# One attention stage on one core: norms from two scalars, 7 cumulative matmuls, weighing on GpSimd

**Profile.** One profiled execution on the slowest core, in us unless ns is written; L12 is line 12 of the kernel. 1 busy time (PEld: TensorE's weight loads), 2 busy tenths in 40 slices (PEclk: granted clock), 3 DMA queues, 4 the chain that ended last, 5 costly groups with the idle time before them and its releaser, 6 DMA issues. The chain is left out here.

```text
span 3543.4 us, 53044 instructions
## 1 busy us (share of the span) xinstructions
PE 2925.1 (83%) x19328; PEld 2113.7 (60%) x19328; DVE 1843.6 (52%) x3708; ACT 1338.6 (38%) x2331; POOL 1436.3 (41%) x1718
## 2 busy tenths in 40 slices
PE   2899999999999986799992119989898969499998
PEld 1455555555555554678872117868686859488876
DVE  1266667767776665123334858393939345223332
ACT  1566655656666642122220105242524224122221
POOL 2755666666656641234432422010101115424333
PEclk9999999999999997899996559999999989699999
DMA  8400010111001010443332343231414079433342
GB/s 283 138 25 31 31 31 31 31 32 60 31 31 31 25 35 32 137 146 129 131 130 76 132 138 90 73 115 60 128 51 136 2 227 301 149 123 127 132 140 82
DMA packets 225223, 339.84 MB, mean 96 GB/s; under 512 B 37367, under 2 KB 133753, under 8 KB 223472
## 3 DMA queue, kind: packets, MB, share of 16 engines
q1 hardware_dynamic: 187856, 248.75, 22.2%
q10 hardware_dynamic: 20768, 42.21, 3.6%
q0 software_dynamic: 16384, 45.99, 3.5%
HBM read 206.70 MB, written 134.82 MB: 96 GB/s over the span
## 5 line engine op out<-in xcount | busy, mean ns | idle before, releaser
L382 POOL TENSOR_SCALAR a_e<-a_e 128x512 f32<-128x512 f32 x640 | 411.2, 643 | 114.2 <-ACT a_e L690 64.1
L1073 PE MATMUL e_ps<-e_w,e_hT 128*128 128x256 f32 x2048 | 447.7, 379 | 1.6 <-ACT e_hT L1091 1.6
L908 DVE TENSOR_TENSOR a_weight<-a_ps,keep 128x512 int32<-128x512 int32 x640 | 396.6, 682 | 88.3 <-PE a_ps L505 88.3
L690 ACT ACTIVATE a_e<-a_ps 128x512 f32<-128x512 f32 x640 | 330.2, 603 | 258.1 <-PE a_ps L480 257.8
L1073 PEld LDWEIGHTS e_ps<-e_w,e_hT 128*128 128x128 f32 x2048 | 386.6, 190 | 54.1 <-ACT e_hT L1091 2.4
L1091 ACT ACTIVATE e_hT<-e_ps,e_b 128x512 f32<-128x512 f32 x256 | 176.5, 690 | 591.0 <-PE e_ps L1061 591.0
L1061 PE MATMUL e_ps<-e_rowsT,e_w_halves 128*128 128x512 f32 x1536 | 365.9, 398 | 10.0 <-POOL e_w_halves L1007 10.0
L684 ACT ACTIVATE a_weight<-a_weight 128x2048 f32<-128x2048 f32 x160 | 305.4, 1909 | 105.2 <-DVE a_weight L908 105.2
L1061 PEld LDWEIGHTS e_ps<-e_rowsT,e_w_halves 128*128 128x128 f32 x1536 | 292.3, 190 | 72.4 <-issue 10.8
L1103 DVE TENSOR_TENSOR e_rowsT<-e_ps,e_rowsT 128x512 fp32r<-128x512 f32 x64 | 41.2, 686 | 468.0 <-ACT e_rowsT L1084 468.0
L1406 POOL TENSOR_TENSOR s_tbd<-s_qv,head_of 128x2048 f32<-128x2048 f32 x8 | 30.8, 3873 | 549.9 <-ACT s_qv L1634 549.9
(11 more groups left out here) (231 smaller groups left out, 5435.8 us busy)
## 6 DMA issues: line engine op xcount, KB each, us to landing
e_w<-in_w SPq DMA_DIRECT2D x64, 1024.0 KB, 9.1
rows<-a_blank ACTq DMA_DIRECT2D x2, 16512.0 KB, 86.7
e_rows<-rows SPq DMA_DIRECT2D x32, 1032.0 KB, 5.3
s_hb<-hT SPq DMA_DIRECT2D x64, 512.0 KB, 4.0
yT<-s_yts SPq DMA_DIRECT2D x64, 256.0 KB, 2.1
o_yT<-yT SPq DMA_DIRECT2D x16, 1024.0 KB, 7.4
a_x<-in_x SPq DMA_DIRECT2D x16, 512.0 KB, 4.6
a_xres<-in_x SPq DMA_DIRECT2D x16, 512.0 KB, 4.3
```

Of the source, the lines that this page charges most:

```text
L382: pool.tensor_scalar(unit, unit, HIGH, LOW, ALU.min, ALU.max).then_inc(clip_step, 1)
L690: act.activation(e_ring[:, G % E_RING, r, :], ps[:, unit_no["E", n, g, r] % BANKS, :], ACT.Exp, scale=0.25).then_inc(exp_done, 1)
L908: dve.tensor_tensor(w_ring[:, G % W_RING, r, :].bitcast(I32), ps[:, unit_no["W", n, g, r] % BANKS, :].bitcast(I32), keep[:, KEEP[g % 5], : ...
L1073: last = pe.matmul(ps[:, 6 + t % 2, 0:D], hT[:, u, j, t * P:(t + 1) * P], w2_sb[:, u, j, :], start=(j == 0), stop=(j == HC - 1))
```

**Timings so far.**

| what | value |
|---|---|
| median of three executions | 3550.78 us |
| profiled execution, its own time | 3545.13 us |
| span of the profile | 3543.4 us |
| TensorE busy in the span | 2925.1 us (83%) |
| VectorE busy in the span | 1843.6 us (52%) |
| ScalarE busy in the span | 1338.6 us (38%) |
| GpSimd busy in the span | 1436.3 us (41%) |
| mean granted TensorE clock | 0.925 of full speed |
| stretch 1300 to 1350 us: TensorE busy, granted clock | 40.98 of 50 us, 0.78 |
| stretch 1350 to 1400 us: TensorE busy, granted clock | 28.31 of 50 us, 0.76 |
| stretch 1400 to 1450 us: TensorE busy, granted clock | 14.19 of 50 us, 0.52 |

**Computes.**

```python
# attention, on xn = layernorm(x)
q, k, v = split_heads(xn @ w_qkv.T); k_y = split_heads(xn @ w_ky.T)
L   = q @ k.T / 4;   L_y = q @ k_y.T / 4            # per head, causal mask
agg = sum(exp(clip(L_y, -15, 15)) * mask, -1) + EPS
r   = log(abs(L) + EPS) - log(agg + EPS)
w   = softplus(r) * mask
out = (w / (sum(w, -1) + EPS)) @ v
x   = x + out @ w_proj.T
# routing, on z = layernorm(x)
score = softmax(z @ Wg + bg); gate = max(score); idx = argmax(score)
pos = number of earlier tokens with the same idx; keep = pos < 512
```

**Change tried.**

- The normalisations of x and of the tokens subtract a scalar and multiply by another in `tensor_scalar`; before, the second was a broadcast operand of `scalar_tensor_tensor`. Epsilon is added to the variance on GpSimd.
- The two masked copies of q are written by ScalarE straight from PSUM, with a scale for each partition; before, ScalarE copied q once and GpSimd made two products.
- The cumulative sums of v take 7 matmuls a batch for 10; GpSimd makes two prefix sums of v for them.
- The values turned back are added to the cumulative part by VectorE from PSUM; before, they were copied, and GpSimd added. Epsilon goes in with them.
- GpSimd multiplies by the reciprocals (`weigh`), at step 50; before, VectorE at step 46.
- The choice of the expert works on the logits in PSUM, with a comparison and product in one instruction for each tile.
- oT has a buffer of its own, and oT, proj, zT, logits, place and the last steps of statistics stand at other steps.

```diff
...
-            25: (("cum", 0, "DVE"),), 26: (("cum", 1, "DVE"),), 27: (("cum", 2, "DVE"),), 31: (("cum", 3, "DVE"),),
+            24: (("cum", 0, "DVE"),), 26: (("cum", 1, "DVE"),), 28: (("cum", 2, "DVE"),), 31: (("cum", 3, "DVE"),),
             34: (("av", 0, "ACT"),), 36: (("av", 1, "ACT"), ("back", 0, "DVE")), 38: (("back", 1, "DVE"),),
             39: (("av", 2, "ACT"),), 41: (("av", 3, "DVE"), ("back", 2, "DVE")), 43: (("back", 3, "DVE"),),
-            48: (("oT", 0, "DVE"), ("oT", 1, "DVE")), 49: (("proj", 0, "DVE"),), 50: (("proj", 1, "DVE"),),
-            64: (("zT", 0, "DVE"), ("zT", 1, "DVE")), 65: (("logits", 0, "DVE"),), 68: (("place", 0, "DVE"),)}
+            53: (("oT", 0, "DVE"), ("oT", 1, "DVE")), 54: (("proj", 0, "DVE"),), 55: (("proj", 1, "DVE"),),
+            65: (("zT", 0, "DVE"), ("zT", 1, "DVE")), 66: (("logits", 0, "DVE"),), 69: (("place", 0, "DVE"),)}
...
-        oT = xnT
+        oT = sb("a_oT", [P, DC, SEQ])
...
+            def weigh(n):
+                pool.wait_ge(rden_ready, START + n + 1)
+                was_read(pool, "back", n, 3)
+                if n + 1 < BATCH:
+                    filled(pool, "rT", n + 1, 1)
+                pool.tensor_tensor(o[:, :, :].rearrange("p t (h d) -> p (t h) d", d=HD),
+                                   t1[:, n % 2, :, :, 0:HD].rearrange("p t h d -> p (t h) d"),
+                                   rden[:, :, :].rearrange("p t h -> p (t h)").unsqueeze(2)
+                                   .broadcast_to([P, TILES * HEADS, HD]), ALU.mult).then_inc(o_ready, 1)
...
                     if at == -15:
-                        pool.wait_ge(veps_ready, START + n + 1)
+                        pool.wait_ge(mv_ready, START + n + 1)
+                        if n:
+                            pool.wait_ge(xn_ready, START + n)
+                        pool.tensor_scalar(veps[:, :], mv[:, :, 1], LN_EPS, None, ALU.add).then_inc(rstd_step, 1)
+                        pool.wait_ge(rstd_step, START + n + 1)
                         pool.tensor_tensor(rstd[:, :], veps[:, :], c["power"][:, :], ALU.pow).then_inc(rstd_ready, 1)
-                    if at in (-4, -1):
-                        k = 0 if at == -4 else 1
-                        was_read(pool, "q", n, k)
-                        if n >= 2:
-                            pool.wait_ge(w_full, START + ROWG * (GROUPS * (n - 2) + 5 * (k + 1)))
-                        for e in range(2):
-                            last = pool.tensor_tensor(q[:, n % 2, k, e, :], qraw[:, k, :],
-                                                      parity[:, e:e + 1].broadcast_to([P, SEQ]), ALU.mult)
-                        last.then_inc(q_ready, 1)
...
-                    if at == 44:
-                        was_read(pool, "cum", n, 3)
-                        was_read(pool, "back", n, 3)
-                        a = t1[:, n % 2, :, :, :].rearrange("p t h d -> p (t h d)")
-                        pool.tensor_tensor(a, a, av[:, :, :, :].rearrange("p t h d -> p (t h d)"), ALU.add)\
-                            .then_inc(t2_ready, 1)
-                    if at == 62:
-                        pool.wait_ge(zveps_ready, START + n + 1)
+                    if at == 12:
+
+                        was_read(pool, "v", n, 1)
+                        filled(pool, "cum", n - 1, 3)
+                        part = [v[:, n % 2, t, :, 0:HD + 1] for t in range(TILES)]
+                        pool.tensor_tensor(v_sum[:, 0, :, :], part[0], part[1], ALU.add).then_inc(v_sum_step, 1)
+                        pool.wait_ge(v_sum_step, START + 2 * n + 1)
+                        pool.tensor_tensor(v_sum[:, 1, :, :], v_sum[:, 0, :, :], part[2], ALU.add)\
+                            .then_inc(v_sum_step, 1)
+                    if at == 50:
+                        weigh(n)
+                    if at == 61:
+                        pool.wait_ge(zmv_ready, START + n + 1)
+                        if n:
+                            pool.wait_ge(z_ready, START + n)
+                        pool.tensor_scalar(zveps[:, :], zmv[:, :, 1], LN_EPS, None, ALU.add).then_inc(zrstd_step, 1)
+                        pool.wait_ge(zrstd_step, START + n + 1)
                         pool.tensor_tensor(zrstd[:, :], zveps[:, :], c["power"][:, :], ALU.pow).then_inc(zrstd_ready, 1)
-                    if at == 66:
+                    if at == 67:
...
             def cumulative(n, t):
-                out = free("cum", n, t)
-                for s in range(t + 1):
-                    last = pe.matmul(out[:, 0:HEADS * (HD + 1)], upper if s == t else ones,
-                                     v[:, n % 2, s, :, 0:HD + 1], start=(s == 0), stop=(s == t))
+                if t == 0:
+                    pe.wait_ge(v_sum_step, START + 2 * n + 2)
+                out = free("cum", n, t)[:, 0:HEADS * (HD + 1)]
+                last = pe.matmul(out, upper, v[:, n % 2, t, :, 0:HD + 1], start=True, stop=(t == 0))
+                if t:
+                    front = v[:, n % 2, 0, :, 0:HD + 1] if t == 1 else v_sum[:, t - 2, :, :]
+                    last = pe.matmul(out, ones, front, start=False, stop=True)
...
-                    filled(act, "proj", n - 3, 1)
...
                 elif kind == "q":
-                    after(act, q_ready, 2 * (n - 1) + i + 1)
-                    dst = qraw[:, i, :]
+
+                    if n >= 2:
+                        act.wait_ge(w_full, START + ROWG * (GROUPS * (n - 2) + 5 * (i + 1)))
+                    filled(act, kind, n, i)
+                    act.activation(q[:, n % 2, i, 0, :], ps[:, bank_of(kind, n, i), :], ACT.Copy, scale=parity[:, 0:1])
+                    dst = q[:, n % 2, i, 1, :]
...
-                act.activation(dst, ps[:, bank_of(kind, n, i), :], ACT.Copy).then_inc(act_read, 1)
+                act.activation(dst, ps[:, bank_of(kind, n, i), :], ACT.Copy,
+                               scale=parity[:, 1:2] if kind == "q" else 1.0).then_inc(act_read, 1)
...
             def aggregate(n):
-                dve.wait_ge(ln_step, START + 2 * n + 1)
+                dve.wait_ge(ln_step, START + n + 1)
+                after(dve, rstd_ready, n)
                 apart(dve, c)
                 for t in range(TILES):
                     last = dve.bn_aggr(mv[:, t, :], stats[:, t, :])
-                last.then_inc(ln_step, 1)
-                dve.wait_ge(ln_step, START + 2 * n + 2)
-                dve.tensor_scalar(veps[:, :], mv[:, :, 1], LN_EPS, None, ALU.add).then_inc(veps_ready, 1)
+                last.then_inc(mv_ready, 1)
...
             def normalise(n):
                 dve.wait_ge(rstd_ready, START + n + 1)
                 for t in range(TILES):
-                    last = dve.scalar_tensor_tensor(out=x_in[:, t, :], in0=x_in[:, t, :], scalar=mv[:, t, 0:1],
-                                                    in1=rstd[:, t:t + 1].broadcast_to([P, D]),
-                                                    op0=ALU.subtract, op1=ALU.mult)
+                    last = dve.tensor_scalar(x_in[:, t, :], x_in[:, t, :], mv[:, t, 0:1], rstd[:, t:t + 1],
+                                             ALU.subtract, ALU.mult)
                 last.then_inc(xn_ready, 1)
+
+            def token_rows(n):
+                dve.wait_ge(zrstd_ready, START + n + 1)
+                for t in range(TILES):
+                    last = dve.tensor_scalar(row[:, n % 2, t, 0:D], row[:, n % 2, t, D:2 * D], zmv[:, t, 0:1],
+                                             zrstd[:, t:t + 1], ALU.subtract, ALU.mult)
+                last.then_inc(z_ready, 1)
...
                 elif kind == "back":
-                    after(dve, t2_ready, n)
+                    if i == 0:
+                        was_read(dve, "cum", n, 3)
                     filled(dve, kind, n, i)
                     k, e = i // 2, i % 2
-                    dve.tensor_copy(av[:, :, k * HPC:(k + 1) * HPC, :].rearrange("p t (r e) d -> p t e r d", e=2)[:, :, e],
-                                    src.rearrange("p (t r m) -> p t r m", t=TILES, r=ROWG)[:, :, :, 0:HD + 1])\
+                    part = t1[:, n % 2, :, k * HPC:(k + 1) * HPC, :].rearrange("p t (r e) d -> p t e r d", e=2)[:, :, e]
+                    turned = src.rearrange("p (t r m) -> p t r m", t=TILES, r=ROWG)
+                    dve.scalar_tensor_tensor(out=part[:, :, :, HD], in0=turned[:, :, :, HD], scalar=EPS,
+                                             in1=part[:, :, :, HD], op0=ALU.add, op1=ALU.add)
+                    dve.tensor_tensor(part[:, :, :, 0:HD], turned[:, :, :, 0:HD], part[:, :, :, 0:HD], ALU.add)\
...
-                    if n + 2 < BATCH:
-                        filled(dve, "v", n + 2, 1)
+                    filled(dve, "proj", n - 1, 1)
                     filled(dve, kind, n, i)
...
                     if i == 0:
                         dve.wait_ge(shift_ready, START + n + 1)
+                        after(dve, o_ready, n - 1)
...
             def divide(n):
```

(98 more changed lines are left out.)

**Effect.** Run time went up by 3.7%.

The changed kernel took 3685.55 us (median of 4 runs, 3678.49 to 3688.4); the kernel before took 3551.45 us beside it. The ratio is 1.0374, with a 95% interval of 1.0356 to 1.0392: it is 134 us slower.

A forecast was written before the change was run, and what follows sets the result against it. The prediction took TensorE to bound the full attention pipeline, 286.22 of 300 us busy. Its terms, -27 - 28 + 5 + 3 = -47 us from 3550.8 us, gave 3504 us, range 3478 to 3530 us.

The forecast's parts named there:

- None of it fills the slack: Work changed on GpSimd, VectorE and ScalarE stays off the TensorE bound, within slack of 87 us or more in 300.
- the token transposes moved by one step: Token transposes stand one step later, a step near 3.8 us, helping the whole wait for token rows to go.
- the weighing behind the scatter: In the drained end, the last batch's weighing follows four scatter issues on GpSimd: about 5 us more, half given back.
- the 3 forecast: Drained end: net +3 us in the sum, for the weighing behind the scatter less shorter chains.
- Three cumulative matmuls: Three of ten cumulative matmuls leave TensorE: 1.7 us a batch, 27 us less in 16 batches.
- The wait for the token rows: TensorE's wait for normalised token rows, 1.9 us a batch, goes whole: about 28 us less.
- Two scalars: Each token row operation on two scalars was estimated at about 400 ns, from 742 ns.
- ScalarE held at the masked queries: ScalarE waits at step -2 for the last W scores of two batches earlier: 0.3 us a batch, 5 us more.
- The strongest way to the other side: Late exponentials stall TensorE on score banks 3.8 us every batch, end loses 10 us: about 3595 us; slower given 0.04.

**Why the prediction was wrong.**

**The main cause.** The forecast was 47 us less; the kernel took 134 us more. The change moved the transposes of the weighed heads and their projections, 5.2 us of TensorE work a batch, from among the last of the ten E groups, where GpSimd's clipping and selecting sets the pace, to behind them. It also gave GpSimd the weighing, at a step where it stands behind the last clips and behind four scatters. With the early steps put back for both, and the weighing still on GpSimd, the kernel took 3543.8 us for 3685.6, 142 us less and a little under the kernel before. That is the whole loss. The place of the heads' work alone is 96 us of it: with the weighing on VectorE, where TensorE does not wait for it, the kernel took 3632.1 us with the late steps and 3536.1 us with the early ones. The other 46 us come from the weighing in GpSimd's queue: at the late steps the weighing on VectorE gave 53 us back, and the scatter put behind the weighing 61 us. With late steps, TensorE runs ahead of GpSimd among the E groups and then waits, 4.2 us a batch for clipped groups and 4.0 us for the weighing. The granted clock falls in and behind these waits (a mean of 0.95 over the full pipeline for 1.00), and that lengthens what TensorE does next.

**"None of it fills the slack" is the step that failed.** The prediction took 286 busy TensorE microseconds in 300, with 213 at most for any other engine (197 for GpSimd), as proof that TensorE bounds every part of a batch and GpSimd none. Those were means over two phases. Two stretches of one batch of the kernel before, the first in the W steps, the second with E groups in flight (us, busy PE, PEld, DVE, ACT, POOL, clock, DMA):

```profile
584.00:588.00 4.00, 4.00 (x32) 1.81 (x25) 3.09 (x6) 2.96 (x4) 0.00 (x0) 1.00 0.00 0
...
620.00:624.00 4.00, 4.00 (x46) 2.21 (x39) 3.06 (x5) 2.99 (x8) 3.60 (x6) 1.00 0.00 0
```

From 604 to 644 us GpSimd was busy in 3.4 to 3.8 of every 4 us, and from 568 to 596 us in at most 2.04. So a saving or a shift was to be priced by its phase. With half of the clipping left out and nothing else touched, the changed kernel fell by 112 us to 3573.2 us, and both waits for GpSimd were gone: this shows the pace of GpSimd as the link. Of what remains, 2.3 us a batch is a wait of TensorE that goes with the late step, too: VectorE reads the turned heads there behind four maskings.

**The moved steps were read as free.** The prediction spoke of the token transposes moved by one step, and not at all of the heads' transposes and projections moved by five. It priced the weighing behind the scatter only for the drained end, 5 us, half of it given back by shorter chains. But step 50 of a batch is step 70 of the batch before in every period, so GpSimd issued its four scatters first each time. With the scatter moved behind the weighing the kernel took 3624.2 us, 61 us less. The place in GpSimd's queue was right in the forecast and its recurrence was missed. The drained end itself, from the last E score to the experts' first read of rows, took 186.3 us for 180.0 before, 6 us more for the 3 forecast. The Trainium skill, PSUM — Partial Sum Buffer, "Engine vs sequencer instructions", calls the queues of ScalarE, VectorE and GpSimd strict FIFO; the trace agrees, with a weighing that starts at 603.48 us, as soon as the fourth scatter issue of 602.49 us is done.

**Three cumulative matmuls, forecast 27 us.** Mis-sized: with the early steps and VectorE's weighing the kernel took 3536.1 us with seven matmuls and 3547.8 us with ten, 11.7 us. Three tenths of the ten's busy time was not what three of them took: 62.4 us in 11 batches became 52.4 us, 0.9 us a batch for 1.7. And 0.5 us a batch came back as a wait for clipped groups.

**The wait for the token rows, forecast 28 us.** Right that it goes: 21.1 us in 11 batches before, nothing in the full pipeline after. Wrong that the time goes with it. With the early steps and VectorE's weighing, the kernel had 14.3 us of new waits for clipped groups in 11 batches and 14.3 us more busy time in its E scores, at unchanged instructions, and the same period as before, 78.4 us for 78.5.

**Two scalars, estimated at 400 ns for 742.** The token rows took a mean of 655 ns in the full pipeline after. Near 400 ns was one of two times that the instruction took, as told below, and there the less frequent one.

**ScalarE held at the masked queries, forecast 5 us.** This was near in size. ScalarE's wait before it writes the masked queries was 2.21 us for 1.04 in the batch looked at, its two products of 687 and 679 ns did come, and TensorE's second group of E scores took 0.55 us longer in every batch from the third on, because the score banks came free later: about 8 us in 14 batches. The strongest way to the other side had this at 3.8 us a batch; it was not what made the loss. A further 0.7 us a batch came up at the ninth E group, where a cumulative product no longer stands ahead of the scores; the forecast had nothing for it. Both readings are from traces, and neither edit was run alone.

**What is left.** With both the steps and the engine put back the rest of the change is worth 13 us (0.9967, 0.9956 to 0.9977), of the 47 forecast, and 11.7 us of it go when the ten matmuls come back. In the traces some 12 us of the 13 lie in the drained end, 168.2 us for 180.0; the full pipeline gained next to nothing, as the new waits and the longer scores took back what the matmuls and the token rows' wait had given.

**What to carry to other kernels.**

In a pipeline whose phases have different limits, read the busy rows of each phase, not those of the period: filler work of the mean bottleneck belongs where another engine sets the pace. Here 5.2 us a batch moved out of there cost 96 us, 6 us a batch, with the clock behind the waits. Before an operation goes to an engine with a strict queue, write down what stands in front of it at that step in every period, its own batch and the neighbours'. And judge a wait that is removed, or work that is saved, by whether its phase is limited by the engine that saves it.

**What the runs showed of the hardware.**

The same VectorE instruction, a 128x256 fp32 `tensor_scalar` with two scalars a partition, took one of two times, and the longer only while GpSimd worked. Source view of the token rows (min/median/max), first all of the changed kernel, then those of its drained end, from 1400 to 1560 us, then all of the kernel with half of GpSimd's clipping left out:

```profile
L756 DVE TENSOR_SCALAR a_row<-a_row,a_zmv,a_zrstd x64: 403/716/777, 303.2 to 1528.1; 128x256 f32<-128x256 f32 x64
...
L756 DVE TENSOR_SCALAR a_row<-a_row,a_zmv,a_zrstd x12: 403/408/414, 1439.9 to 1528.1; 128x256 f32<-128x256 f32 x12
```

```profile
L757 DVE TENSOR_SCALAR a_row<-a_row,a_zmv,a_zrstd x64: 399/408/793, 285.8 to 1425.9; 128x256 f32<-128x256 f32 x64
```

The 12 of the drained end met no work of GpSimd and took 403 to 414 ns. Of the 52 others, 13 took as little and 39 took 712 to 777 ns. With half of the clipping left out 38 of 64 took the short time and 26 still 695 to 793 ns: the median fell from 716 to 408 ns because more of them took the short time, not because the long time shrank. The Trainium skill, GPSIMD Engine Reference, "Key points", says that GpSimd shares its interfaces to SBUF with VectorE, with contention when VectorE runs in a mode with two ports or has two inputs in SBUF; these rows agree that there is contention, and which of the two conditions holds here no run shows. The instruction of the kernel before, with its broadcast operand, had a median of 824 ns and a shortest of 470 ns. So the new form gained 108 ns in the medians and 67 ns in the shortest.

The clock had not been expected to matter at all: in 900 us of full pipeline it was 1.00 before and 0.95 after, and 1.00 again with the steps put back. TensorE's longest single wait there was 1.9 us before, 4.1 us after, and 0.9 us with the steps put back.
